# Attention scores: two stacked 128-row products replaced by three 64-row products of two heads side by side

### Which function is being tuned?

```python
xn = _layernorm(x, axis=-1)
q = jnp.einsum('btc,chd->bhtd', x, query_mat)       # x here is xn; k and v in the same way
w = jnp.einsum('bhtd,bhzd->bhtz', q, k) * d_k ** 0.5
w = jnp.where(causal, w, -jnp.inf)
w = jax.nn.softmax(w, axis=-1)
o = jnp.einsum('bhtz,bhzd->bhtd', w, v)
attn = jnp.einsum('btc,cz->btz', o, linear_m1)      # o with its heads side by side
...
return x + attn + ffn(xn)    # ffn: shared expert + 3 of 31 gated experts + xn
```

### What does the change do?

The three products high x high, low x high and high x low (of q x k) are made by matmuls of 64 rows, straight from where the split leaves the parts: head 0 in rows 0 to 63, head 1 in rows 64 to 127, alternating, each into its own PSUM tile. The product low x low is no longer made. The spreading DMAs and their waits are gone. Both heads of a query tile are scored at once, at steps 0, 2, 4 and 6 of a pair, in the order s = 3, 2, 1, 0; s = 0 lies in the second bank of its tile, so that it can stand beside s = 1. VectorE writes the masked scores to `probs` in SBUF instead of back to PSUM, and Exp works there in place, so PSUM is free once a row is maxed, not once it is exponentiated. The splits of q and k write straight to `q_parts` and `k_parts`; the second copy of q's high part is gone.

```diff
-        ORDER = [(s, h) for s in (3, 0, 2, 1) for h in range(2)]
+        ORDER = [(s, h) for s in (3, 2, 1, 0) for h in range(2)]
+        SCORE_AT = {0: 0, 2: 2, 4: 4, 5: 6}
+        EARLIER_ROWS = {0: 0, 2: 2, 4: 4, 6: 4}
...
-        def parts_of(kind, n):
+        def parts_of(kind, n, pair):
             if kind == "q":
-                return q_stage[:, 1, :], q_stage[:, 0, :]
-            return tuple(k_stage[:, part, n * BANK:(n + 1) * BANK] for part in (LOW, HIGH))
-        SPREADS = 4
-        def spread_count(pair):
-            return DMA * SPREADS * (pair // 2 + 1)
+                return q_of(pair, LOW), q_of(pair, HIGH)
+            return tuple(k_of(pair, part)[:, n * BANK:(n + 1) * BANK] for part in (LOW, HIGH))
+        def q_of(pair, part):
+            return q_parts[pair % 2][0][:, part, :]
+        def k_of(pair, part):
+            return k_parts[pair % 2][part]
+        def probs_of(u, i):
+            s, h = ORDER[i]
+            return probs[u % 2][h][:, row_at(s):row_at(s + 1)]
+        def score_bank(s, h):
+            at = BANK if s == 0 else 0
+            return scores[h][:, at:at + 2 * P * (s + 1)]
...
-            def spread(u, h):
-                rows = slice(h * DK, (h + 1) * DK)
-                done = qk_spread[u % 2][h]
-                sp.wait_ge(*lowered("q", 0, u))
-                for order in range(2):
-                    sp.dma_start(q_parts[u % 2][h][order * DK:(order + 1) * DK, :, :].bitcast(F32),
-                                 q_stage[rows, order:order + 2, :].bitcast(F32)).then_inc(done, DMA)
-                if u == 0:
-                    sp.wait_ge(*lowered("k", 0, u))
-                sp.wait_ge(*lowered("k", 1, u))
-                for part in range(2):
-                    sp.dma_start(k_parts[u % 2][h][part * DK:(part + 1) * DK, :].bitcast(F32),
-                                 k_stage[rows, part, :].bitcast(F32)).then_inc(done, DMA)
...
-            for u in range(PAIRS):
-                for h in range(2):
-                    spread(u, h)
-                if u == 0:
-                    sp.wait_ge(w_split, SPLIT[V_, V_LATE.start])
-                    sp.dma_start(wm_raw.rearrange("p (n z) -> p n z", z=C), wm.rearrange("(n p) z -> p n z", p=P)).then_inc(wm_in, DMA)
-                    sp.dma_start(b1_sb[:, :], b1).then_inc(b1_in, DMA)
-                    sp.dma_start(b2_sb[:, :], b2).then_inc(b2_in, DMA)
+            sp.wait_ge(w_split, SPLIT[V_, V_LATE.start])
+            sp.dma_start(wm_raw.rearrange("p (n z) -> p n z", z=C), wm.rearrange("(n p) z -> p n z", p=P)).then_inc(wm_in, DMA)
+            sp.dma_start(b1_sb[:, :], b1).then_inc(b1_in, DMA)
+            sp.dma_start(b2_sb[:, :], b2).then_inc(b2_in, DMA)
...
-            def score(u, i):
-                s, h = ORDER[i]
-                row = u * ROWS + i
-                if i < 2:
-                    pe.wait_ge(qk_spread[u % 2][h], spread_count(u))
-                if row < 2:
-                    for half in range(2):
-                        last_at_start = last_use(RING + 2 * row + half, len(START))
-                        if last_at_start is not None:
+            def score(u, first):
+                s = ORDER[first][0]
+                row = u * ROWS + first
+                if first == 0:
+                    if u == 0:
+                        pe.wait_ge(*lowered("k", 0, u))
+                    pe.wait_ge(*lowered("k", 1, u))
+                    for bank_at in range(RING, len(START_BANKS)):
+                        last_at_start = last_use(bank_at, len(START))
+                        if u == 0 and last_at_start is not None:
                             pe.wait_ge(*freed_count(last_at_start))
-                if row >= 2:
-                    pe.wait_ge(rows_exped, row - 1)
+                if u > 0 or EARLIER_ROWS[first] > 0:
+                    pe.wait_ge(rows_maxed, u * ROWS + EARLIER_ROWS[first])
                 width = 2 * P * (s + 1)
-                for order in range(2):
-                    q = q_parts[u % 2][h][:, order, s * P:(s + 1) * P]
-                    for start in range(0, width, BANK):
-                        cols = slice(start, min(start + BANK, width))
-                        last = nc.tensor.matmul(scores[row % 2][:, cols], q, k_parts[u % 2][h][:, cols],
-                                                start=order == 0, stop=order == 1)
-                last.then_inc(rows_scored, 1)
+                passes = ((HIGH, HIGH), (LOW, HIGH), (HIGH, LOW))
+                starts = range(0, width, BANK)
+                for start in starts:
+                    cols = slice(start, min(start + BANK, width))
+                    for n, (of_q, of_k) in enumerate(passes):
+                        for h in range(2):
+                            rows = slice(h * DK, (h + 1) * DK)
+                            done = nc.tensor.matmul(score_bank(s, h)[:, cols], q_of(u, of_q)[rows, s * P:(s + 1) * P],
+                                                    k_of(u, of_k)[rows, cols], start=n == 0, stop=n == len(passes) - 1)
+                            if start == starts[-1] and n == len(passes) - 1:
+                                done.then_inc(rows_scored, 1)
...
                 act.wait_ge(rows_maxed, row + 1)
-                nc.scalar.activation(probs[u % 2][h][:, row_at(s):row_at(s + 1)], scores[row % 2][:, 0:2 * P * (s + 1)],
+                nc.scalar.activation(probs_of(u, i), probs_of(u, i),
                                      ACT.Exp, bias=neg_max[:, u % 2, i:i + 1], scale=-1.0,
                                      accum_out=row_sum[:, u % 2, i:i + 1]).then_inc(rows_exped, 1)
...
             def high_qk(kind, n, u):
                 dve.wait_ge(*freed(kind, n, u))
-                if u >= 0:
-                    for h in range(2):
-                        dve.wait_ge(qk_spread[u % 2][h], spread_count(u))
-                raw = qk_raw[:, RAW[kind, n], :]
-                if kind == "q":
-                    last = nc.vector.tensor_copy(q_stage[:, 0::2, :], raw.unsqueeze(1).to_broadcast([P, 2, OWN]))
-                else:
-                    last = nc.vector.tensor_copy(parts_of(kind, n)[1], raw)
-                last.then_inc(qk_high, 1)
+                if u > 0:
+                    dve.wait_ge(rows_scored, u * ROWS)
+                nc.vector.tensor_copy(parts_of(kind, n, u + 1)[1], qk_raw[:, RAW[kind, n], :]).then_inc(qk_high, 1)
             def low_qk(kind, n):
                 dve.wait_ge(qk_high, split_count(kind, n, 0))
-                dst, high = parts_of(kind, n)
+                dst, high = parts_of(kind, n, 0)
                 nc.vector.tensor_tensor(dst, qk_raw[:, RAW[kind, n], :], high.bitcast(F32), ALU.subtract).then_inc(qk_lowered, 1)
             def row_max(u, i):
...
                 dve.wait_ge(rows_scored, row + 1)
-                at = scores[row % 2][:, 0:width]
-                nc.vector.tensor_tensor_reduce(at, at, mask[:, T - width:T], -1.0, -2 * NEG, ALU.add, ALU.min,
+                nc.vector.tensor_tensor_reduce(probs_of(u, i), score_bank(s, h), mask[:, T - width:T], -1.0, -2 * NEG, ALU.add, ALU.min,
                                                neg_max[:, u % 2, i:i + 1]).then_inc(rows_maxed, 1)
```

More of the change, by code:

```diff
@@ L214, in build @@
         qk_lowered = sem("qk_lowered")
-        qk_spread = [[sem(f"qk_spread{s}{h}") for h in range(2)] for s in range(2)]
         rows_scored = sem("rows_scored")
@@ L537, in lower @@
                 pool.wait_ge(qk_high, split_count(kind, n, u))
-                dst, high = parts_of(kind, n)
+                dst, high = parts_of(kind, n, u)
                 nc.gpsimd.tensor_tensor(dst, qk_raw[:, RAW[kind, n], :], high.bitcast(F32),
@@ L560, in scale @@
                 u, i = divmod(row, ROWS)
-                s, h = ORDER[i]
-                at = probs[u % 2][h][:, row_at(s):row_at(s + 1)]
+                at = probs_of(u, i)
                 pool.wait_ge(rows_inverted, row + 1)
@@ L822, in _ @@
                 for step in range(ROWS):
-                    if u < PAIRS:
-                        score(u, step)
+                    if u < PAIRS and step in SCORE_AT:
+                        score(u, SCORE_AT[step])
                     for kind, n in stages(PE_STEPS, u, step):
@@ L992, in _ @@
                             round_w1(d)
-                        for h in range(2):
-                            act.wait_ge(qk_spread[(PAIRS - 1) % 2][h], spread_count(PAIRS - 1))
                         round_w2(0)
```

### Where does the old version spend its time?

The page is one execution under the profiler, slowest core; times in us unless marked ns, Lnnn a source line. Parts: engine busy times, 40 slices in busy tenths (PEclk is TensorE's granted clock), DMA queues, the critical chain, the costliest instruction groups (busy, mean ns, idle before and its releaser), DMA issues.

```text
span 248.3 us, 3860 instructions; the slowest of 8 cores (244.9 to 248.3 us)
## 1 busy us (share of the span) xinstructions
PE 217.7 (88%) x1276; PEld 154.3 (62%) x1276; DVE 187.5 (76%) x400; ACT 152.3 (61%) x318; POOL 144.9 (58%) x148
## 2 busy tenths in 40 slices
PE   5498399799899999999999999899999996866773
PEld 1275278576666776776776766665767864644542
DVE  0578268676988786886786786566777899999994
ACT  2387246577486665765756856758766755555641
POOL 3248246495595574384393493336865868777750
PEclk9889979999999999999999999999999999999999
DMA  6608919539229339239149059652253547556401
GB/s 133 210 0 169 235 28 210 129 67 220 55 50 216 75 75 216 51 77 218 46 98 220 22 120 218 185 172 105 83 166 103 181 140 237 139 197 186 159 3 42
DMA packets 15971, 32.62 MB, mean 131 GB/s; under 512 B 2576, under 2 KB 9264, under 8 KB 15952
## 3 DMA queue, kind: packets, MB, share of 16 engines
q1 hardware_dynamic: 15136, 31.92, 50.8%
q10 hardware_dynamic: 816, 0.46, 0.7%
HBM read 15.27 MB, written 0.33 MB: 63 GB/s over the span
## 4 chain that ended last, share of the span: by engine, by line
PE 54%; DVE 20%; DMA 9%; issue 7%; SPq 7%; ACT 2%; POOL 1%; DVEq 0%; ACTq 0%
PE ring L711 14%; PE o_ps L734 14%; PE scores L697 12%; DVE w_raw L1111 6%; DMA k_parts<-k_stage 6%; SPq L448 3%; SPq L455 3%; DVE qk_raw L1111 3%; DMA x_sb<-x 3%; DVE w_low L1130 2%; PE ring L657 2%; PE ring L663 2%; PE ring L658 2%; DVE q_parts L1119 1%; DVE q_parts L1124 1%
## 5 line engine op out<-in xcount | busy, mean ns | idle before, releaser
L1077 DVE CUSTOM_DVE_ANT_0 scores<-scores,mask 128x1024 f32<-128x1024 f32 (+3 forms) x64 | 52.8, 827 | 27.2 <-PE scores L697 26.6
L565 POOL TENSOR_SCALAR probs<-probs,row_inv 128x1024 f32<-128x1024 f32 (+3 forms) x64 | 51.0, 811 | 38.0 <-DVE row_inv L1083 38.0
L888 ACT ACTIVATE probs<-scores,neg_max 128x1024 f32<-128x1024 f32 (+3 forms) x64 | 50.9, 798 | 18.3 <-DVE neg_max L1077 18.3
L697 PE MATMUL scores<-k_parts,q_parts 128*128 128x512 f32 (+1 forms) x192 | 51.7, 382 | 8.3 <-DMA k_parts<-k_stage 7.0
L711 PE MATMUL ring<-ident,probs 128*128 128x128 f32 x320 | 49.0, 280 | 0.0
L711 PEld LDWEIGHTS ring<-ident,probs 128*128 128x128 f32 x320 | 35.7, 141 | 16.5 <-issue 9.1
L734 PE MATMUL o_ps<-turned,v_all 128*64 128x256 f32 (+1 forms) x384 | 45.2, 356 | 0.4 <-DVE o_low L1103 0.4
L871 ACT ACTIVATE turned<-ring 128x512 f32<-128x512 f32 x48 | 27.9, 599 | 24.0 <-PE ring L711 24.0
L697 PEld LDWEIGHTS scores<-k_parts,q_parts 128*128 128x128 f32 x192 | 31.4, 191 | 15.3 <-DMA k_parts<-k_stage 9.0
L539 POOL TENSOR_TENSOR k_stage<-qk_raw,k_stage 128x512 fp32r<-128x512 f32 x15 | 21.4, 1424 | 24.6 <-DVE k_stage L1061 24.6
L734 PEld LDWEIGHTS o_ps<-turned,v_all 128*64 128x64 f32 x384 | 22.2, 136 | 17.0 <-issue 11.2
(11 more groups left out here) (144 smaller groups left out, 384.5 us busy)
## 6 DMA issues: line engine op xcount, KB each, us to landing
q_parts<-q_stage SPq DMA_DIRECT2D x32, 256.0 KB, 4.5
k_parts<-k_stage SPq DMA_DIRECT2D x32, 256.0 KB, 4.9
k_parts<-gate_store SPq DMA_DIRECT2D x16, 512.0 KB, 4.1
xn<-w SPq DMA_DIRECT2D x16, 128.0 KB, 4.0
x_sb<-w SPq DMA_DIRECT2D x16, 128.0 KB, 3.8
w_raw<-wv SPq DMA_DIRECT2D x2, 256.0 KB, 6.6
w_raw<-wm SPq DMA_DIRECT2D x1, 512.0 KB, 5.3
w_raw<-wk SPq DMA_DIRECT2D x1, 448.0 KB, 6.9
```

Of the source, the lines that this page charges most:

```text
L565: nc.gpsimd.tensor_scalar(at, at, row_inv[:, u % 2, i:i + 1], 1.0, ALU.mult, ALU.mult).then_inc(rows_scaled, 1)
L697: last = nc.tensor.matmul(scores[row % 2][:, cols], q, k_parts[u % 2][h][:, cols], start=order == 0, stop=order == 1)
L888: nc.scalar.activation(probs[u % 2][h][:, row_at(s):row_at(s + 1)], scores[row % 2][:, 0:2 * P * (s + 1)], ACT.Exp, bias=neg_max[:, u % 2, ...
L1077: nc.vector.tensor_tensor_reduce(at, at, mask[:, T - width:T], -1.0, -2 * NEG, ALU.add, ALU.min, neg_max[:, u % 2, i:i + 1]).then_inc(rows ...
```

### How long did it take before?

| | |
|---|---|
| time, median of 3 runs | 249.63 us (249.15 to 249.87) |
| profiled execution: slowest core, first to last instruction | 248.3 us (cores: 244.9 to 248.3) |
| busy: TensorE (PE) / its weight loads (PEld) | 217.7 us (88%) / 154.3 us (62%) |
| busy: VectorE (DVE) / ScalarE (ACT) / GpSimd (POOL) | 187.5 us (76%) / 152.3 us (61%) / 144.9 us (58%) |
| mean granted TensorE clock of the cores | 0.984 to 0.993 |
| chain that ended last, by engine | PE 54%, DVE 20%, DMA 9%, issue 7%, DMA queue (SPq) 7% |
| moved by DMA | 32.62 MB in 15971 packets, mean 131 GB/s |

### What happened to the run time?

Change in run time: +3.3%.

The changed kernel takes 258.5 us (median; the kernel before 249.75 us in the same comparison): 1.033 times as long, 95% interval 1.028 to 1.038. It is slower by about 8.7 us, where 245.0 us was forecast, and lies outside the range of 239 to 254 us.

A forecast was written before the change was run, and what follows sets the result against it. The prediction took the kernel as bound by the spreading DMAs at first, then by TensorE alone from about 50 to 170 us. It summed 249.6 - 9 (start) + 4.5 (longer pairs) to about 245 us, range 239 to 254.

The forecast's parts named there:

- The spreading DMAs hold up the start: Start of the kernel: without spreads, the second pair's big rows end earlier, which removes 8 to 10 us, once.
- The forecast's own landmark: End of the second pair's big score rows: 49.1 us before, estimated at 39 to 41 us after the change.
- Three 64-row products of two heads side by side: Steady pair's scores on TensorE: 3.5 to 4.2 us instead of 4.7 us, a gain of 0.5 to 1.2 us.
- A new wait of 1.2 us: Pair's border: TensorE idles about 1.2 us while VectorE copies the last turn and maxes the last 256-column row.
- perhaps 0.4 us more for two maxed rows: Within a pair, wait before s = 1: perhaps 0.4 us; two 1024-column rows take 2.7 us, hidden behind projections and attends.
- lying on TensorE alone from about 50 us on: Kernel before: the chain of waits was read as on TensorE alone from about 50 to 170 us.
- A pair gets 0.4 to 0.9 us longer: Steady pairs, score gain against new waits: each pair 0.4 to 0.9 us longer, 3 to 6 us over 6.5 pairs.
- The strongest way to the other side: Two heads' 64-row matmuls do not overlap: scores 7.0 us a pair, about 264 us in all; slower in any way 0.20.
- The experts' stage: The stage after the last attend: claimed to be unchanged.

### Why the time rose instead of falling

The main cause is the order of VectorE's list under a new dependency. In the changed kernel both PSUM score tiles hold the two heads of one query tile, so the next pair's first scores wait until VectorE has maxed all eight rows of the pair. VectorE's list had the copy of the last turn, and in one pair the gating's affinities (a one-off step of the experts' gate), ahead of the last, small row. With nothing changed but that order (the last row's max ahead of the copy, and the affinities behind it) the kernel took 246.2 us instead of 258.5 us: this wait cost 12.3 us, more than the whole loss of 8.7 us. The idle time ahead of scores fell from 1.29 to 0.19 us a pair.

Point by point, with what was forecast in bold:

- **The spreading DMAs hold up the start; without them 8 to 10 us go.** The mechanism and the size were right for the spreads by themselves: taken out of the old kernel alone, with the old order of rows, they gave 8.8 us (241.2 us). What failed is the step from there to the changed kernel: the whole gain was booked for it as well. When the second pair starts, the old kernel without spreads is 7.6 us ahead of the kernel before, the changed one only 2.7 us. In the first two pairs TensorE waited 4.9 us ahead of scores in the kernel before, mostly for spreads, and 0.3 us without them, but 8.2 us for maxed rows in the changed kernel, 3.64 us of this in the one gap behind the affinities, a one-off step on VectorE. So the second pair took 22.0 us from start to start instead of 17.5 us, and the lead was gone. The forecast's own landmark, the end of the second pair's 1024-column scores at 39 to 41 us, was met: 40.3 us (median of the cores; 46.5 us before, and 42.0 against 49.2 us at the latest core). But it no longer marked the same progress. Of its 6.2 us 3.5 us come from the fact that both heads' big rows are now scored side by side at the start of the pair, with the projections behind them. A saving at the start is only worth what the next stages hand on, and these stages were changed as well.
- **Three 64-row products of two heads side by side cost 3.5 to 4.2 us instead of 4.7 us.** Right in kind and nearly in size: by start to start 4.27 us instead of 5.40 us, so both ends were put too low, but the gain of 1.13 us lies in the upper part of the forecast 0.5 to 1.2 us. The Trainium skill says the same of such tiles in "TensorEngine Tiling (Array Packing)", section "Key Properties": tiles operate independently and can run matmuls in parallel. The trace agrees: matmuls of the two heads start 0 to 47 ns apart, and such a pair follows the one before after 0.23 us, as a single 128-row product does.
- **A new wait of 1.2 us for the last turn's copy and the last row, and perhaps 0.4 us more for two maxed rows.** Right in the steady pairs: 1.21 us and 0.18 us in the trace of the slowest core, 1.29 us a pair as the mean of four pairs. The second came ahead of the second query tile and not the third, though the forecast had the two 1024-column rows hide behind other work: between them VectorE's copy of q took 1.38 us, where a copy of this size otherwise took 0.43 us. What the forecast left out is the first two pairs, where the waits ahead of the second and third query tile were 0.4 to 1.6 us each, and the affinities. These add 2.4 us to the wait behind the second pair's last turn. The chain of before had them already, though the forecast read it as lying on TensorE alone from about 50 us on:

```profile
61.13 0.69 DVE turned L1087
62.38 2.32 DVE aff L1166
```

There TensorE lost 1.10 us to them; in the changed kernel the gap was 3.64 us, and the stretch of at least 3.4 us at 1.2 GHz that followed made the next scores 0.9 us longer on the slowest core.

- **A pair gets 0.4 to 0.9 us longer.** This step failed in the steady part: a pair got 1.47 us longer (18.13 to 19.60 us). (By the forecast's own terms, 1.2 to 1.6 us of waits less a gain of 0.5 to 1.2 us, the upper end would have been 1.1 us.) The term that was missing is the price of the neighbours. Turns cost 0.89 us a pair more and projections 0.34 us more, although not one instruction of them changed. Of this 1.23 us, 0.56 us came back when the score products were made 128 rows high again in the same schedule; it is the price of changing the array's tile shape around each score block. The Trainium skill, "TensorEngine Tiling (Array Packing)", section "Key Properties", has the rule: a change of tiling mode drains TensorE. The traces agree, with 203 ns instead of 28 ns from the last transposition to a score block. Of the other 0.67 us, 0.24 and 0.17 us stand at the two waits, where the last transposition and the last projection product are counted to their end (273 instead of 28 ns, 397 instead of 230 ns), and 0.18 us is one more turn that an attend follows and not scores; 0.1 us is left. So the two waits cost some 0.4 us a pair beyond their idle time. Four pairs of 1.47 us are 5.9 us, and so the steady part alone lost more than half of what the start could bring.
- **The strongest way to the other side: the heads do not overlap, 264 us.** The kernel was slower, but not in this way. They overlap, and do so even with the three products of one head written ahead of those of the other (258.4 us, no change).
- The experts' stage is indeed unchanged: 56.5 us before, 56.2 us after, from the last attend to the end.

The sum, then, in the starts of the pairs against the kernel before: 2.7 us ahead at the second pair, then 4.5 us lost in the second pair, 2.0 us in the third and 5.9 us in the next four, and 1.5 us regained behind them, is 8.2 us in the span. And by experiments: with the spreads gone alone 241.2 us; the rest of the change adds 17.3 us to that, 12.3 us through the order of VectorE's list and 5.0 us that stay with the best order tried. These 5.0 us are there when pair 4 starts (74.2 against 69.2 us). Beside them stand 4.9 us of waits for maxed rows in the first two pairs, against 0.3 us in the old kernel without spreads; that these waits are their cause was not tried by an experiment. In the steady part that order still costs 0.32 us a pair (18.43 against 18.11 us): narrower scores (1.10 us less) pay less than turns, projections and the rest of the wait cost. With the last row maxed first, the changed kernel is 3.8 us faster than the kernel before.

### What carries over to other kernels?

When a change makes a buffer come free later or all at once, read the in-order list of the engine that frees it, one-off work included: whatever stands ahead of the last freeing instruction is now on the critical path, and moving it behind can be worth more than the change (here 12.3 us by moving two entries). Price a new tile shape of matmuls with its neighbours, since the blocks ahead of it and behind it pay for the change of shape. And when one change has a part that is sure to gain, measure this part alone: here it gave 8.8 us, which the other parts hid.

### What did the runs show of the hardware?

- A matmul block of another tile shape costs its neighbours: from the last 128-column transposition of a turn to the next matmul it took 28 ns when that was a 128-row product, and 203 ns when it was a 64-row one (or an attend, 128 rows by 64 columns); from the last score matmul to a turn it took 120 ns (128 rows) or 207 ns (64 rows).
- Matmuls of two row halves start pairwise, 0 to 53 ns apart, in whichever of two orders the kernel has them: alternating, or three of one half and then three of the other. A pair of heads' scores cost 4.27 and 4.29 us.
- VectorE's copy of q to `q_parts`, 128x512 from SBUF to SBUF, took 1.38 us when GpSimd's subtraction with both inputs in SBUF had begun just ahead of it, where the same copy for k took 0.43 us. In the timeline of the changed kernel:

```profile
86.71 0.43 DVE L1047 CAST k_parts<-qk_raw 128x512 fp32r<-128x512 f32 x1 [0.36 <-ACT qk_raw L865]
...
87.22 1.27 POOL L530 TENSOR_TENSOR k_parts<-qk_raw,k_parts 128x512 fp32r<-128x512 f32 x1 [5.76 <-DVE k_parts L1047]
...
87.41 1.38 DVE L1047 CAST q_parts<-qk_raw 128x512 fp32r<-128x512 f32 x1 [0.27 <-ACT qk_raw L865]
```

The copy ends 0.3 us after the subtraction does. So it was at every overlap of the two on core 0 of this kernel: copies that began 1.10, 0.89, 0.42 and 0.16 us ahead of the subtraction's end took 1.38, 1.18, 0.70 and 0.45 us. On the chain the copy stands ahead of the second big row's max. The Trainium skill, "SBUF — State Buffer", section "Summary: rules for kernel authors", states that of a VectorE operation in a two-port mode and a GpSimd operation that reads SBUF the second to issue is blocked until the first is done. This trace agrees; that the block itself, and not the copy's place in the list, holds up the scores was not tried alone.
